# Second convolution of a four-layer graph network: operands, results and residual laid out place by place, the four graphs innermost

## What was changed

The tiles of the second convolution get the order place, graph: `h_hi` and `h_lo` (3 blocks of 74 places with padding, by 4 graphs), `h_sum`, `conv_q`, `conv`, `h1` and `x2T_b`. Two passes that come in from the order graph, place read their input with the graph as the innermost step (`h1` from PSUM, `x2T_b` from `x2T`), and two that go back to it write or read `conv_hi` and `conv_lo` in the same way. A tap then reads `h_hi[:, src, j:j + width]`, places times four graphs. Number and sizes of the instructions stay.

```diff
...
-        h_hi = sb("h_hi", [3, Q, PHW], F32R)
-        h_lo = sb("h_lo", [3, Q, PHW], F32R)
-        h_sum = sb("h_sum", [H])
+        h_hi = sb("h_hi", [3, PHW, Q], F32R)
+        h_lo = sb("h_lo", [3, PHW, Q], F32R)
+        h_sum = sb("h_sum", [PHASE, Q])
...
-        conv_q = sb("conv_q", [Q, WIDE])
+        conv_q = sb("conv_q", [WIDE, Q])
...
-        def phases(ap):
-            return ap.rearrange("p (c r) -> p r c", r=2)
-        def phases_q(tile):
-            return tile.rearrange("p (q c r) -> p r q c", q=Q, r=2)
+        def by_place(tile):
+            return tile.rearrange("p (q n) -> p n q", q=Q)
+        def places(tile):
+            return tile.rearrange("p (n q) -> p n q", q=Q)
+        def phases(tile):
+            return tile.rearrange("p (c r q) -> p r c q", r=2, q=Q)
...
         def inside(tile):
...
-            return tile[:, :, :, PAD // 2:PAD // 2 + PHASE]
+            return tile[:, :, PAD // 2:PAD // 2 + PHASE]
...
             def taps(g, first, last):
...
-                    mm = split_product(ps, unit, h_hi[:, src, :, j:j + width], h_lo[:, src, :, j:j + width], j == 0, j == count - 1)
+                    mm = split_product(ps, unit, h_hi[:, src, j:j + width], h_lo[:, src, j:j + width], j == 0, j == count - 1)
...
             def shift_x2T(g):
...
-                act.activation(x2T_b[:, :].rearrange("p (r c) -> p r c", r=2), phases(x2T[g % 2][:, :]),
-                               ACT.Identity, bias=aff[:, 3:4]).then_inc(s_x2Tb, 1)
+                act.activation(places(x2T_b[:, :]), by_place(x2T[g % 2][:, :]), ACT.Identity, bias=aff[:, 3:4]).then_inc(s_x2Tb, 1)
...
             def take_h1(g):
...
-                act.activation(h1[:, :], ps_2[:, :], ACT.Relu, bias=aff[:, 2:3], scale=aff[:, 0:1]).then_inc(s_h1, 1)
+                act.activation(places(h1[:, :]), by_place(ps_2[:, :]), ACT.Relu, bias=aff[:, 2:3], scale=aff[:, 0:1]).then_inc(s_h1, 1)
...
-                act.copy(inside(h_hi)[:, 0:2], phases_q(h1[:, :])).then_inc(s_h1hi, 1)
+                act.copy(inside(h_hi)[:, 0:2], phases(h1[:, :])).then_inc(s_h1hi, 1)
...
             def take_sum(g):
...
-                act.copy(inside(h_hi)[:, 2], h_sum[:, :].rearrange("p (q c) -> p q c", q=Q)).then_inc(s_hshi, 1)
+                act.copy(inside(h_hi)[:, 2], h_sum[:, :, :]).then_inc(s_hshi, 1)
...
             def take_q(g):
...
-                act.activation(conv_q[:, :, :].rearrange("p q c -> p (q c)"), ps_r[:, 0:Q * WIDE],
+                act.activation(conv_q[:, :, :].rearrange("p c q -> p (c q)"), ps_r[:, 0:Q * WIDE],
...
             def conv_high(g):
...
-                act.activation(phases(conv_hi[:, :]), conv[:, :].rearrange("p (r c) -> p r c", r=2), ACT.Relu).then_inc(s_convhi, 1)
+                act.activation(by_place(conv_hi[:, :]), places(conv[:, :]), ACT.Relu).then_inc(s_convhi, 1)
...
             def low_h1(g):
...
-                dve.tensor_tensor(inside(h_lo)[:, 0:2], phases_q(h1[:, :]), inside(h_hi)[:, 0:2].bitcast(F32), ALU.subtract).then_inc(s_h1lo, 1)
+                dve.tensor_tensor(inside(h_lo)[:, 0:2], phases(h1[:, :]), inside(h_hi)[:, 0:2].bitcast(F32), ALU.subtract).then_inc(s_h1lo, 1)
...
             def sum_h1(g):
...
-                dve.tensor_tensor(h_sum[:, :], phases(h1[:, :])[:, 0, :], phases(h1[:, :])[:, 1, :], ALU.add).then_inc(s_hs, 1)
+                dve.tensor_tensor(h_sum[:, :, :], phases(h1[:, :])[:, 0], phases(h1[:, :])[:, 1], ALU.add).then_inc(s_hs, 1)
...
             def conv_odd(g):
...
-                dve.scalar_tensor_tensor(out=conv[:, H:W], in0=ps_n[:, H:W], scalar=aff[:, 1:2], in1=x2T_b[:, H:W],
+                dve.scalar_tensor_tensor(out=phases(conv[:, :])[:, 1], in0=places(ps_n[:, H:W]), scalar=aff[:, 1:2], in1=phases(x2T_b[:, :])[:, 1],
...
-                dve.scalar_tensor_tensor(out=conv[:, 0:H], in0=ps_n[:, H:W], scalar=aff[:, 4:5], in1=x2T_b[:, 0:H],
+                dve.scalar_tensor_tensor(out=phases(conv[:, :])[:, 0], in0=places(ps_n[:, H:W]), scalar=aff[:, 4:5], in1=phases(x2T_b[:, :])[:, 0],
...
             def conv_even(g):
...
-                dve.scalar_tensor_tensor(out=conv[:, 0:H], in0=ps_n[:, 0:H], scalar=aff[:, 1:2], in1=conv[:, 0:H],
+                dve.scalar_tensor_tensor(out=phases(conv[:, :])[:, 0], in0=places(ps_n[:, 0:H]), scalar=aff[:, 1:2], in1=phases(conv[:, :])[:, 0],
...
             def conv_low(g):
...
-                dve.scalar_tensor_tensor(out=phases(conv_lo[:, :]), in0=conv[:, :].rearrange("p (r c) -> p r c", r=2),
-                                         scalar=0.0, in1=phases(conv_hi[:, :].bitcast(F32)), op0=ALU.max, op1=ALU.subtract).then_inc(s_convlo, 1)
+                dve.scalar_tensor_tensor(out=by_place(conv_lo[:, :]), in0=places(conv[:, :]),
+                                         scalar=0.0, in1=by_place(conv_hi[:, :].bitcast(F32)), op0=ALU.max, op1=ALU.subtract).then_inc(s_convlo, 1)
...
             def low_h1(g):
...
-                pool.tensor_tensor(inside(h_lo)[:, 0:2], phases_q(h1[:, :]), inside(h_hi)[:, 0:2].bitcast(F32), ALU.subtract).then_inc(s_h1lo, 1)
+                pool.tensor_tensor(inside(h_lo)[:, 0:2], phases(h1[:, :]), inside(h_hi)[:, 0:2].bitcast(F32), ALU.subtract).then_inc(s_h1lo, 1)
...
             def low_sum(g):
...
-                pool.tensor_tensor(inside(h_lo)[:, 2], h_sum[:, :].rearrange("p (q c) -> p q c", q=Q), inside(h_hi)[:, 2].bitcast(F32),
+                pool.tensor_tensor(inside(h_lo)[:, 2], h_sum[:, :, :], inside(h_hi)[:, 2].bitcast(F32),
...
             def conv_cross(g):
...
-                halves = conv[:, :].rearrange("p (r q c) -> p r q c", r=2, q=Q)
+                halves = phases(conv[:, :])
...
-                pool.tensor_tensor(halves[:, 1], halves[:, 1], conv_q[:, :, 1:PHASE + 1], ALU.add)
+                pool.tensor_tensor(halves[:, 1], halves[:, 1], conv_q[:, 1:PHASE + 1], ALU.add)
...
-                pool.tensor_tensor(halves[:, 0], halves[:, 0], conv_q[:, :, 0:PHASE], ALU.subtract).then_inc(s_conv, 1)
+                pool.tensor_tensor(halves[:, 0], halves[:, 0], conv_q[:, 0:PHASE], ALU.subtract).then_inc(s_conv, 1)
...
```

## The program it belongs to

```python
x = _layernorm(x + _L0_gnn_ref(x, nodemask, adj, L0_gnn_W))
x = _layernorm(x + _L1_gnn_ref(x, adj, L1_gnn_weight, L1_gnn_bias))
x = _layernorm(x + _L2_gnn_ref(x, adj, ...))
x = _layernorm(x + _L3_gnn_ref(x, adj, L3_gnn_W, L3_gnn_b))

# in _L2_gnn_ref
xc = transpose(x, (0, 2, 1))                                  # features x places
h = relu(_bn(_conv1d(xc, conv1_w, 0), ...))                   # one tap
h = _bn(_conv1d(h, conv2_w, 8), ...)                          # 17 taps, padding 8
x_conv = transpose(relu(h + xc), (0, 2, 1))
...                                                           # x_nmp: messages over near neighbours
gi = concatenate([x_conv, x_nmp]) @ w_ih.T + b_ih
gh = x @ w_hh.T + b_hh
r, z = sigmoid(gi_r + gh_r), sigmoid(gi_z + gh_z)
return (1 - z) * tanh(gi_n + r * gh_n) + z * x
```

## Baseline

| what | value |
|---|---|
| time, median of 3 runs | 145.45 us |
| profiled execution, span of the slowest core | 143.5 us |
| spans of the 8 cores | 142.6 to 143.5 us |
| TensorE matmul busy | 122.4 us, 85% |
| VectorE busy | 94.5 us, 66% |
| ScalarE busy | 82.6 us, 58% |
| GpSimd busy | 80.8 us, 56% |
| tap matmuls into ps_n, 216 of them | 62.2 us busy, 285 to 295 ns each |
| tap matmuls into ps_r, 96 of them | 28.1 us busy, 288 to 304 ns each |
| ScalarE x2T_b, 4 times | 768 ns each |
| ScalarE h_hi from h1, 4 times | 664 ns each |
| ScalarE conv_hi, 4 times | 691 ns each |
| VectorE conv_lo, 4 times | 690 ns each |
| GpSimd h_lo from h1, 3 times | 1315 ns each |

### Its profile

One profiled execution on the slowest core, in us unless ns is written; L12 is line 12 of the kernel. 1 busy time (PEld: TensorE's weight loads), 2 busy tenths in 40 slices (PEclk: granted clock), 3 DMA queues, 4 the chain that ended last, 5 costly groups with the idle time before them and its releaser, 6 DMA issues. The chain is left out here.

```text
span 143.5 us, 2728 instructions; the slowest of 8 cores (142.6 to 143.5 us)
## 1 busy us (share of the span) xinstructions
PE 122.4 (85%) x805; PEld 108.5 (76%) x805; DVE 94.5 (66%) x331; ACT 82.6 (58%) x193; POOL 80.8 (56%) x158
## 2 busy tenths in 40 slices
PE   0396899789999999999999999999999999955600
PEld 0174665469997988899998899998889999953500
DVE  3214746897688966999832589575587847587660
ACT  3325175779773886851589674368584098173522
POOL 8260059308999894328992048836834891642642
PEclk9999999999999999999999999999999999997555
DMA  4899992000000000000000000000001002001002
GB/s 110 198 347 310 331 354 110 2 0 5 2 2 0 5 0 0 0 2 5 0 0 0 0 5 0 0 0 9 0 0 73 0 2 78 0 0 73 2 0 73
DMA packets 2610, 7.52 MB, mean 52 GB/s; under 512 B 546, under 2 KB 1059, under 8 KB 2083
## 3 DMA queue, kind: packets, MB, share of 16 engines
q1 hardware_dynamic: 2448, 7.34, 15.8%
q10 hardware_dynamic: 148, 0.02, 0.1%
HBM read 6.31 MB, written 1.05 MB: 51 GB/s over the span
## 5 line engine op out<-in xcount | busy, mean ns | idle before, releaser
L1205 POOL TENSOR_TENSOR rstd<-var,half 128x4 f32<-128x4 f32 (+2 forms) x22 | 19.6, 895 | 19.5 <-DVE var L893 19.0
L403 PE MATMUL ps_n<-h_hi,w_hi 128*128 128x256 f32 x72 | 21.2, 295 | 0.3 <-DVE h_lo L981 0.3
L405 PE MATMUL ps_n<-h_hi,w_lo 128*128 128x256 f32 x72 | 20.5, 285 | 0.0
L404 PE MATMUL ps_n<-h_lo,w_hi 128*128 128x256 f32 x72 | 20.5, 285 | 0.0
L810 ACT ACTIVATE x<-res,shift,rstd 128x128 f32<-128x128 f32 x39 | 16.2, 488 | 5.5 <-POOL shift L1216 5.4
L403 PEld LDWEIGHTS ps_n<-h_hi,w_hi 128*128 128x128 f32 x72 | 13.6, 189 | 0.6 <-issue 0.5
L404 PEld LDWEIGHTS ps_n<-h_lo,w_hi 128*128 128x128 f32 x72 | 13.6, 189 | 0.1
L405 PEld LDWEIGHTS ps_n<-h_hi,w_lo 128*128 128x128 f32 x72 | 13.6, 189 | 0.0
L877 DVE BATCH_NORM_STATS2 stats<-res 128x6 f32<-128x128 f32 x48 | 10.7, 282 | 1.8 <-POOL res L1289 1.4
L403 PE MATMUL ps_r<-h_hi,w_hi 128*128 128x264 f32 x32 | 9.7, 304 | 0.0
L1238 POOL TENSOR_TENSOR h_lo<-h,h_hi 128x512 fp32r<-128x512 f32 x3 | 3.9, 1315 | 9.9 <-ACT h_hi L744 9.9
(11 more groups left out here) (278 smaller groups left out, 402.5 us busy)
## 6 DMA issues: line engine op xcount, KB each, us to landing
inputs<-in_inputs SPq DMA_DIRECT2D x3, 1024.0 KB, 16.4
staging<-in_conv SPq DMA_DIRECT2D x1, 1152.0 KB, 10.5
out<-x SPq DMA_DIRECT2D x3, 256.0 KB, 2.1
staging<-in_gates SPq DMA_DIRECT2D x1, 576.0 KB, 14.3
inputs<-in_inputs SPq DMA_DIRECT2D x1, 512.0 KB, 5.7
inputs<-in_inputs SPq DMA_DIRECT2D x2, 256.0 KB, 7.3
matrices<-in_matrices SPq DMA_DIRECT2D x1, 256.0 KB, 7.6
out<-x SPq DMA_DIRECT2D x1, 128.0 KB, 2.0
```

The source lines that it names most:

```text
L403: pe.matmul(ps, wh, hi, start=start, stop=False)
L404: pe.matmul(ps, wh, lo, start=False, stop=False)
L405: return pe.matmul(ps, wl, hi, start=False, stop=stop)
L1205: pool.tensor_tensor(rstd[i][:, c], var[i][:, c], half[:, 0:b - a], ALU.pow).then_inc(s_rstd[i], 1)
```

## A guess before measuring

The prediction took TensorE, busy 85% of the span, to set the pace. From 145.45 us it took 1.4 for the taps and added 0.4 for the first group and 0.2 for later ones: 144.65, given as 144.7 us, range 143.8 to 145.8.

## On the chip

The edit cost 0.61% of the run time.

The changed kernel takes 146.36 us (median of 7 runs, 146.04 to 147.01) against 145.45 us before (7 runs, 145.1 to 145.97). The ratio is 1.0061 with a 95% interval of 1.004 to 1.0081: slower by 0.9 us. Forecast was 144.7 us, faster. A few executions in these series took 157 to 158 us, with a granted clock of 0.78 to 0.83 on the cores of one die, and are left out of all ratios and comparisons.

A forecast was written before the change was run, and what follows sets the result against it.

The forecast's parts named there:

- Fewer runs make a tap cheaper: In the 312 tap matmuls: reading one run instead of four saves about 4.4 ns each, 1.4 us in all.
- Nearly all on the path: For the tap matmuls on TensorE: nearly all of the 1.4 us saved shortens the kernel's time.
- h1 slower by 0.4 us, at once in the first group: First group's start, where TensorE already waits 0.35 us for h_lo: the slower hopping pass adds about 0.4 us.
- The hopping passes in SBUF, plus 0.2 to 0.5 us each: Three ScalarE passes and one VectorE pass per group hop 512 bytes: estimated 0.2 to 0.5 us more per 0.78 us pass.
- Later groups hide it: Hand-overs from conv_lo to the gates after the first group: 0.98 us of room nearly covers two slower passes; 0.2 us added.
- The tail after the last gates doesn't change: End of the kernel, behind the last gates: no change in time, so no term in the sum.
- The strongest way to the other side: Hopping passes double to about 1.5 us, delaying the start and three later hand-overs: 146.2 us; chance of slower 0.17.

## Looking back

### Why the prediction was wrong

The main cause, outright: three passes a group that hop 512 bytes between single elements in SBUF take 1.1 to 1.2 us where they took 0.69 to 0.77 us, and at two of the four groups this lands on the path to the end. With the old order of `conv` at these two groups alone (the second and the last) the kernel took 144.93 us, with it at the last alone 145.54 us, with it nowhere 146.36 us. Each of the two places costs 0.6 to 0.8 us. They outweigh what the taps gain: with the taps' side alone (the passes on `conv` as before, the taps reading one run) the kernel took 144.84 us against 145.45 us, faster by 0.56% (0.37 to 0.75%).

Point by point:

- **Fewer runs make a tap cheaper.** Right, and nearly to size. The forecast took 4.4 ns off each of 312 matmuls, from the distance between starts in taps (122.4 ns) and in the gates, which read one run of 256 columns (118.0 ns). Measured over all taps of one core: 122.0 to 118.2 ns, and 125.6 to 122.5 ns for the 264-column ones, 1.1 us instead of 1.4 us.
- **"Nearly all on the path."** Too much. With the taps' side alone the whole kernel gained 0.6 to 0.8 us of 1.1. The largest single loss, a step of 0.35 to 0.37 us before `v` is turned in the third group, is one that the forecast had no term for: one of GpSimd's passes there took 0.80 us for 0.23 us, since it now fell on a VectorE pass that it had just escaped before. Another 0.20 us is lost where TensorE comes earlier and `x` isn't ready.
- **h1 slower by 0.4 us, at once in the first group.** Wrong. `h1` reads PSUM with the 512-byte step and kept its 778 ns; the first taps' wait for `h_lo` stayed at 0.3 us. The forecast gave one price to all four hopping passes.
- **The hopping passes in SBUF, plus 0.2 to 0.5 us each.** Right: +0.45 us (x2T_b and conv_hi), +0.40 us (conv_lo), against steps of 8 bytes before. The Trainium skill (Vector Engine (DVE) Microarchitecture Reference, 5.2 Measured stream behaviour on trn2) gives VectorE 1.05 ns a column with adjacent elements and 1.7 to 2.0 ns where one or more ports hop 4 KiB with every element. That is a difference of 0.7 to 0.9 ns, an estimate from that page for the hop here; the trace agrees for conv_lo: 402 ns more over 512 columns, 0.79 ns each.
- **"Later groups hide it", at 0.2 us in all.** This is the step that failed and turned the sign. It rested on the room of one group, 0.98 us between the first group's conv_lo and its gates. That group did hide it. The second group, in the same trace of before, had 0.46 us (78.81 to 79.27 us) for passes that grow by 0.84 us, and TensorE's timeline shows a step of 0.54 us there. In a kernel with one swap in VectorE's last list, conv_high of the second group was also started earlier, with the same slow passes: it went from 146.14 to 145.34 us, and the step was gone.
- **"The tail after the last gates doesn't change."** Wrong, and worth 0.63 us. The forecast looked at whether the last gates wait for conv_lo. They don't: they read it 1.8 us after it was done before the change, and still 1.0 us after it in the changed kernel. VectorE's own list was the link: behind conv_lo come a relu, GpSimd's residual, the statistics and then the last gates' work, and before the change VectorE reached that work within 0.05 us of its input.
- **The strongest way to the other side** had the right time (146.2 us) by partly other terms: it had passes of 1.5 us, 0.7 us for `h1` and three hand-overs at half a microsecond. It was passes of 1.1 us, nothing for `h1`, and two hand-overs at 0.6 us or more. That the times agree is partly luck.

A first reading of the tail fell too: with the third group's relu moved ahead of conv_lo of the last group, the kernel still took 146.14 us, since GpSimd's residual was held up beside conv_lo (2.08 us for 1.28).

The parts add up between the first group's gates and the last weights on `y`. There the new order of `conv` costs 1.22 us with four-run taps (72.92 to 74.14 us) and 1.23 us with one-run taps (72.52 to 73.75 us), medians of eight cores. The times of whole kernels add up less well: 1.2 us (145.44 to 146.6) and 1.5 us (144.84 to 146.36). The difference lies outside that stretch; the first inputs arrive at moments that differ from core to core and run to run by more than half a microsecond, and no run separates their share.

### What to carry to other kernels

A layout has a reader and a writer: what it saves TensorE is set against what it costs the passes that turn it, and the room is looked up at every hand-over of the trace of before, not at one. An engine's list is a hand-over too; what stands behind a slower pass is late even where nobody waits for its result. Here the order could be turned back for nothing where the sum is read from PSUM, and that kept 0.6 to 0.8 us of the 1.1 us. And where passes of GpSimd and VectorE start within a tenth of a microsecond of each other, a shift of 0.05 us elsewhere can make one wait for the other, as it did before `v`.

### What the runs showed of the hardware

- ScalarE read PSUM with a step of 512 bytes in the same 778 ns as adjacent elements, and VectorE and ScalarE read it with a step of 16 bytes in 478 and 488 ns against 476 and 488 ns. The same 512-byte step in SBUF, in place of one of 8 bytes, cost ScalarE 0.45 us over 512 elements, 0.9 ns each, whether it was on the read (x2T_b) or on the write (conv_hi).
- Matmuls that read four runs of 64 columns start 122.0 ns apart, those that read 256 in a row 118.2 ns, at a granted clock of 1.00 in both stretches (2.4 GHz): 3.8 ns, about 1.3 ns for each break.
- GpSimd's passes over `conv` in runs of four elements took 734 and 846 ns (686 and 798 before), its low part of the sum 735 ns (689), and that of `h1`, which had stepped over every second element, 1284 ns (1315).
- GpSimd was held up beside a VectorE pass with two inputs in SBUF, and VectorE hardly: its residual took 2.08 us beside conv_lo (1.10 us, as ever) against 1.28 us alone, and its pass of 4 elements took 0.80 us when it started 0.02 to 0.05 us ahead of VectorE's `gd`, against 0.23 us with 0.07 to 0.09 us.
